# Last expert stage: router choice and gates made in two halves of the tiles, the first block's gates of two experts loaded alone

## Reference, cut to the stage that changes

The program is a chain of a depthwise convolution with attention, a convolution, linear attention, a top-2 SwiGLU expert layer, causal attention and a last top-2 GELU expert layer. Only the last layer is touched by the changed code paths. There are 4096 tokens (`B * N`), 128 channels, 8 experts and a hidden size of 256.

## Time and profile before

| | before |
|---|---|
| median of 3 runs | 1129.46 us (1127.99 to 1132.74) |
| profiled execution | 1133.26 us, span 1131.5 us |
| PE busy | 887.4 us (78%) |
| DVE busy | 774.6 us (68%) |
| ACT busy | 592.8 us (52%) |
| mean granted TensorE clock | 0.89 of full speed |

### The profile page before, as it was taken

One profiled execution on the slowest core, in us unless ns is written; L12 is line 12 of the kernel. 1 busy time (PEld: TensorE's weight loads), 2 busy tenths in 40 slices (PEclk: granted clock), 3 DMA queues, 4 the chain that ended last, 5 costly groups with the idle time before them and its releaser, 6 DMA issues. The chain is left out here.

```text
span 1131.5 us, 20106 instructions
## 1 busy us (share of the span) xinstructions
PE 887.4 (78%) x6569; PEld 705.0 (62%) x6570; DVE 774.6 (68%) x1839; ACT 592.8 (52%) x1274; POOL 270.9 (24%) x290
## 2 busy tenths in 40 slices
PE   3499999958175369999913688897989668999998
PEld 2377977836164269999912456565666446777775
DVE  3465667686926946666616577786868647889887
ACT  0044443434426445554502655666767557888885
POOL 1395000032300064444157772411000000000000
PEclk8799999969586569999966899898999788999999
DMA  9703000000001045565414854432430014443330
GB/s 383 309 7 113 8 0 0 1 0 1 1 1 74 1 113 152 153 151 148 119 49 126 213 156 116 111 100 77 111 75 2 1 39 125 124 109 83 93 83 19
DMA packets 57467, 100.44 MB, mean 89 GB/s; under 512 B 7730, under 2 KB 29250, under 8 KB 55992
## 3 DMA queue, kind: packets, MB, share of 16 engines
q1 hardware_dynamic: 52856, 90.30, 27.6%
q0 software_dynamic: 4544, 9.32, 3.6%
HBM read 81.76 MB, written 17.83 MB: 88 GB/s over the span
## 5 line engine op out<-in xcount | busy, mean ns | idle before, releaser
L2260 DVE TENSOR_REDUCE f_neg_max<-psum 128x1 f32<-128x128 f32 (+7 forms) x128 | 95.9, 751 | 24.6 <-PE psum L2071 23.7
L2356 ACT ACTIVATE f_prob<-psum,f_neg_max 128x128 f32<-128x128 f32 (+7 forms) x128 | 95.0, 743 | 31.3 <-DVE f_neg_max L2260 29.8
L1788 DVE TENSOR_TENSOR e_weighted_lo<-e_weighted,e_weighted_hi 128x512 fp32r<-128x512 f32 x128 | 88.5, 691 | 23.3 <-ACT e_weighted_hi L1722 17.4
L1716 ACT ACTIVATE e_hid<-psum,f_b 128x512 f32<-128x512 f32 x128 | 87.6, 690 | 31.5 <-PE psum L90 29.6
L1401 POOL DMA_INDIRECT e_x_in<-x_rows,e_gather_from x78 | 74.3, 952 | 109.9 <-PE psum L1423 56.8
L2085 PE MATMUL psum<-ident,f_prob 128*128 128x128 f32 x576 | 90.4, 286 | 12.1 <-DVE f_probT L2266 7.1
L1784 DVE TENSOR_TENSOR e_weighted<-e_hid,e_gate_all 128x512 f32<-128x512 f32 x128 | 87.6, 685 | 10.1 <-DMA e_gate_all<-gate_rows 10.1
L1722 ACT CAST e_weighted_hi<-e_weighted 128x512 fp32r<-128x512 f32 x128 | 78.4, 612 | 7.7 <-DVE e_weighted L1784 7.7
L1479 ACT ACTIVATE e_gate<-psum 128x256 f32<-128x256 f32 (+1 forms) x117 | 44.8, 383 | 71.3 <-PE psum L90 71.2
L2069 PE MATMUL psum<-f_k,f_q 128*128 128x512 f32 (+2 forms) x192 | 68.9, 418 | 14.7 <-DMA f_q<-qk_parts 14.7
L1514 DVE TENSOR_TENSOR e_hidT<-e_gate,psum 128x256 f32<-128x256 f32 (+1 forms) x117 | 48.8, 417 | 39.4 <-ACT e_gate L1479 39.0
(11 more groups left out here) (408 smaller groups left out, 2315.3 us busy)
## 6 DMA issues: line engine op xcount, KB each, us to landing
e_gate_all<-gate_rows SPq DMA_DIRECT2D x16, 1024.0 KB, 9.1
e_w_raw<-in_w SPq DMA_DIRECT2D x78, 171.0 KB
conv_xs<-in_x_rows SPq DMA_DIRECT2D x8, 1152.0 KB, 20.2
qk_parts<-y SPq DMA_DIRECT2D x32, 256.0 KB, 4.5
f_q<-qk_parts SPq DMA_DIRECT2D x32, 256.0 KB, 5.5
f_k<-qk_parts SPq DMA_DIRECT2D x20, 256.0 KB, 6.1
y_rows<-y SPq DMA_DIRECT2D x39, 128.0 KB
conv_taps<-in_taps SPq DMA_DIRECT2D x8, 512.0 KB, 20.7
```

Source lines behind the costliest of these rows:

```text
L1716: s.activation(hid[n % HID][:], ps[:, n % 4], ACT.Gelu, bias=k.f1_b[:, n:n + 1]).then_inc(hid_taken, 1)
L1788: v.tensor_tensor(w_lo[n % RING], weighted[n % RING][:], w_hi[n % RING].bitcast(F32), ALU.subtract).then_inc(lo_ready, 1)
L2260: v.tensor_reduce(neg_max[:, n:n + 1], sc(n), AX.X, ALU.max, negate=True).then_inc(max_ready, 1)
L2356: s.activation(prob[n % 4][:, 0:(n // HEADS + 1) * P], sc(n), ACT.Exp, bias=neg_max[:, n:n + 1], accum_out=total[:, n:n + 1]).then_inc(pro ...
```

```diff
--- before.py
+++ after.py
@@ -1111,7 +1111,8 @@
         act.wait_ge(self.centred, self.past + 1)
         s.activation(flat2(self.prob), flat2(self.logit), ACT.Exp).then_inc(self.exped, 1)
 
-    def vector(self, dve):
+    def vector(self, dve, half_done=None):
         v = self.k.nc.vector
         logit, prob, top, tot, inv = self.logit, self.prob, self.top, self.tot, self.inv
         over = lambda t: t.unsqueeze(2).to_broadcast([P, TILES, E])
@@ -1132,14 +1133,8 @@
         dve.wait_ge(self.chain, 5 * self.past + 4)
         v.tensor_tensor(prob[:], prob[:], over(inv[:]), ALU.mult).then_inc(self.chain, 1)
         dve.wait_ge(self.chain, 5 * self.past + 5)
-        for i in range(TILES):
-            v.max(top[:, i], prob[:, i]).then_inc(self.topped, 1)
-        for i in range(TILES):
-            dve.wait_ge(self.topped, TILES * self.past + i + 1)
-            v.max_index(self.places[:, i], top[:, i], prob[:, i]).then_inc(self.found, 1)
-        dve.wait_ge(self.found, TILES * self.past + TILES)
-        v.tensor_copy(flat2(self.ids), flat2(self.places)).then_inc(self.floated, 1)
         if self.swiglu:
+            self.choose(dve, slice(0, TILES), 1)
             v.tensor_tensor(tot[:], top[:, :, 0], top[:, :, 1], ALU.add).then_inc(self.weighed, 1)
             dve.wait_ge(self.weighed, 4 * self.past + 1)
             v.tensor_scalar(tot[:], tot[:], 1e-9, None, ALU.add).then_inc(self.weighed, 1)
@@ -1148,10 +1143,27 @@
             dve.wait_ge(self.weighed, 4 * self.past + 3)
             v.tensor_tensor(self.weight[:], top[:, :, 0:2], inv[:].unsqueeze(2).to_broadcast([P, TILES, 2]),
                             ALU.mult).then_inc(self.weighed, 1)
-        else:
-            v.tensor_copy(self.weight[:], top[:, :, 0:2]).then_inc(self.weighed, 4)
-        dve.wait_ge(self.floated, self.past + 1)
-        dve.wait_ge(self.weighed, 4 * self.past + 4)
+            dve.wait_ge(self.floated, self.past + 1)
+            dve.wait_ge(self.weighed, 4 * self.past + 4)
+            return
+        for half in range(2):
+            some = slice(half * TILES // 2, half * TILES // 2 + TILES // 2)
+            self.choose(dve, some, half + 1)
+            v.tensor_copy(self.weight[:, some], top[:, some, 0:2]).then_inc(self.weighed, 1)
+            dve.wait_ge(self.floated, self.past + half + 1)
+            dve.wait_ge(self.weighed, 4 * self.past + half + 1)
+            half_done(half, some)
+    def choose(self, dve, some, part):
+        v = self.k.nc.vector
+        each = range(some.start, some.stop)
+        for i in each:
+            v.max(self.top[:, i], self.prob[:, i]).then_inc(self.topped, 1)
+        for i in each:
+            dve.wait_ge(self.topped, TILES * self.past + i + 1)
+            v.max_index(self.places[:, i], self.top[:, i], self.prob[:, i]).then_inc(self.found, 1)
+        dve.wait_ge(self.found, TILES * self.past + some.stop)
+        v.tensor_copy(self.ids[:, some], self.places[:, some]).then_inc(self.floated, 1)
 
 
 PAIRS = 2 * B * N
@@ -1592,6 +1604,7 @@
         w_lo = [sb(f"weighted_lo{i}", [P, T], F32R)[:] for i in range(RING)]
         yT = sb("yT", [P, T])
         picked, gated, g_turned, g_taken = sem("picked"), sem("gated"), sem("g_turned"), sem("g_taken")
+        first_loaded = [sem(f"first_loaded{e}") for e in range(2)]
         g_stored, g_loaded = sem("g_stored"), [[sem(f"g_loaded{i}{h}") for h in range(2)] for i in range(2)]
         hid_ready, hid_taken, multiplied = sem("hid_ready"), sem("hid_taken"), sem("multiplied")
         hi_ready, lo_ready, used = sem("hi_ready"), sem("lo_ready"), sem("used")
@@ -1624,11 +1637,19 @@
         with nc.Block() as block:
             @block.sync
             def _(sp):
+                def load_some(i, parity, some, loaded):
+                    rows = gate_rows[some, i * T:i * T + T].unsqueeze(0).to_broadcast([P, some.stop - some.start, T])
+                    sp.dma_start(gate_all[parity][:, some], rows).then_inc(loaded, 16)
                 def load(i, parity):
-                    for h in range(2):
-                        some = slice(h * E // 2, h * E // 2 + E // 2)
-                        rows = gate_rows[some, i * T:i * T + T].unsqueeze(0).to_broadcast([P, E // 2, T])
-                        sp.dma_start(gate_all[parity][:, some], rows).then_inc(g_loaded[parity][h], 16)
+                    if i == 0:
+                        for e in range(2):
+                            load_some(i, parity, slice(e, e + 1), first_loaded[e])
+                        load_some(i, parity, slice(2, E // 2), g_loaded[parity][0])
+                    else:
+                        load_some(i, parity, slice(0, E // 2), g_loaded[parity][0])
+                    load_some(i, parity, slice(E // 2, E), g_loaded[parity][1])
 
                 for i in range(BLOCKS):
                     sp.wait_ge(g_taken, i + 1)
@@ -1679,7 +1700,7 @@
                         pe.wait_ge(y_taken, i - 1)
                     if first and n < BLOCKS:
                         if n == 0:
-                            pe.wait_ge(gated, 3)
+                            pe.wait_ge(gated, 4)
                         turn_gates(BLOCKS + n, G_T[0:2 * E], gates_split.bitcast(F32))
                     pe.wait_ge(lo_ready, i * PER + n + 1)
                     e, c = divmod(n, NC)
@@ -1690,6 +1711,7 @@
                         tok = bass.ds(i * T, T)
                         if first:
                             pe.wait_ge(g_taken, 2 * BLOCKS)
+                            pe.wait_ge(picked, 10)
                         t.matmul(YT[parity], b2_hi[:], gT_split[:, tok], start=False, stop=False)
                         t.matmul(YT[parity], b2_lo[:], gT_split[0:E, tok], start=False, stop=True).then_inc(y_ready, 1)
                     if ahead(i, n, AHEAD):
@@ -1697,8 +1719,8 @@
 
                 for n in range(AHEAD):
                     up(0, n)
-                pe.wait_ge(gated, 1)
                 for g in range(BLOCKS):
+                    pe.wait_ge(gated, 2 * g // BLOCKS + 1)
                     turn_gates(g, G_T[0:E], gates)
                 steps(pe.Fori, body)
                 pe.wait_ge(y_taken, BLOCKS)
@@ -1754,28 +1776,34 @@
             @block.vector
             def _(dve):
                 v = nc.vector
-                r.vector(dve)
-                over = lambda t: t.unsqueeze(2).to_broadcast([P, TILES, E])
-                ids8 = k.expert_ids[:].unsqueeze(1).to_broadcast([P, TILES, E])
-                v.tensor_tensor(gates[:], ids8, over(r.ids[:, :, 0]), ALU.is_equal).then_inc(picked, 1)
-                v.tensor_tensor(pick[:], ids8, over(r.ids[:, :, 1]), ALU.is_equal).then_inc(picked, 1)
+                def make_gates(half, some):
+                    over = lambda t: t.unsqueeze(2).to_broadcast([P, TILES // 2, E])
+                    ids8 = k.expert_ids[:].unsqueeze(1).to_broadcast([P, TILES // 2, E])
+                    v.tensor_tensor(gates[:, some], ids8, over(r.ids[:, some, 0]), ALU.is_equal).then_inc(picked, 1)
+                    v.tensor_tensor(pick[:, some], ids8, over(r.ids[:, some, 1]), ALU.is_equal).then_inc(picked, 1)
+                    dve.wait_ge(picked, half * 4 + 2)
+                    v.tensor_tensor(gates[:, some], gates[:, some], over(r.weight[:, some, 0]), ALU.mult).then_inc(picked, 1)
+                    v.tensor_tensor(pick[:, some], pick[:, some], over(r.weight[:, some, 1]), ALU.mult).then_inc(picked, 1)
+                    dve.wait_ge(picked, half * 4 + 4)
+                    v.tensor_tensor(gates[:, some], gates[:, some], pick[:, some], ALU.add).then_inc(gated, 1)
+                r.vector(dve, make_gates)
                 v.tensor_copy(b2_hi[:], k.f2_b[:]).then_inc(picked, 1)
-                dve.wait_ge(picked, 3)
-                v.tensor_tensor(gates[:], gates[:], over(r.weight[:, :, 0]), ALU.mult).then_inc(picked, 1)
-                v.tensor_tensor(pick[:], pick[:], over(r.weight[:, :, 1]), ALU.mult).then_inc(picked, 1)
+                dve.wait_ge(picked, 9)
                 v.tensor_tensor(b2_lo[:], k.f2_b[0:E], b2_hi[0:E].bitcast(F32), ALU.subtract).then_inc(picked, 1)
-                dve.wait_ge(picked, 6)
-                v.tensor_tensor(gates[:], gates[:], pick[:], ALU.add).then_inc(gated, 1)
-                dve.wait_ge(gated, 1)
+                dve.wait_ge(gated, 2)
                 v.tensor_copy(gates_split[:, :, 0:E], gates[:]).then_inc(gated, 1)
-                dve.wait_ge(gated, 2)
+                dve.wait_ge(gated, 3)
                 v.tensor_tensor(gates_split[:, :, E:], gates[:], gates_split[:, :, 0:E].bitcast(F32),
                                 ALU.subtract).then_inc(gated, 1)
 
                 def weigh(i, parity, n):
                     e, c = divmod(n, NC)
-                    if c == 0 and e in (0, E // 2):
+                    first = isinstance(i, int) and i == 0
+                    if first and c == 0 and e < 2:
+                        dve.wait_ge(first_loaded[e], 16)
```

(1 more changed line is left out.)

## The result

| | before | after |
|---|---|---|
| median of 8 runs | 1128.30 us (1122.63 to 1132.74) | 1122.45 us (1118.70 to 1124.22) |
| ratio to before | 1 | 0.9938, 95% interval 0.9918 to 0.9958 |
| span of the profiled execution | 1131.5 us | 1120.5 us |
| PE / DVE / ACT busy | 887.4 / 774.6 / 592.8 us | 882.8 / 774.5 / 593.2 us |

The ratio stands for a gain of 7.0 us, with an interval of 4.7 to 9.3 us; the two medians differ by 5.85 us. The two spans differ by 11.0 us, which is more than the change did. The first `max` of the last stage starts at 914.25 us before and at 911.58 after, and all that lies ahead of it is the same code. So 2.67 us of the 11.0 are spread of earlier stages, and the stage itself has to be measured from its own first `max`.

The account below looks back on a forecast made before the run. The prediction took a serial head, and after it TensorE, to set the end of the last stage. It counted 6.6 us for the head and 0.3 us for the clock, giving 1122.6 us, range 1119.5 to 1126.2 us.

Parts of the forecast that it names:

- Half a choice: Last stage's head: choosing for 16 tiles takes 3.3 us, first half of gates ready at 919.4 us, first load starts at 922.5.
- The load: First load in the head: a transfer of 256 KB needs 5.5 us to land, so expert 0 is there by 926 to 928 us.
- the case that would have left 4.4 us: Head: the load of 256 KB takes as long as that of 1 MB; 4.4 us left, within 0.5%.
- What ends last: Head: ScalarE's copies of turned blocks end last, moving its first high part from 935.3 to about 928.7 us, 6.6 us sooner.
- The clock: As the products begin: a shorter idle time may lift TensorE's clock earlier, counted as 0.3 us.
- The slower case: First block: four small loads bring later experts late, TensorE loses some 9 us at clock 0.54; about 1132 us, chance 0.04.

## Why the prediction was right, and where it was off

The main cause: the time up to the first product of the last stage was a serial chain, and it became 7.06 us shorter (22.50 to 15.44 us from the router's first `max` to the first product that uses the gates; this stretch is called the head here), because the first store and load start after half of the choice and because the first weighing waits for 256 KB instead of 1 MB. Another 1.3 us came from TensorE's clock in the first block, the stretch from that product to the block's bias product. The kernel went from 1128.30 to 1122.45 us, with a ratio of 0.9938 (0.9918 to 0.9958); 1122.6 us was forecast, and faster by over 0.5% was the likeliest case, with 0.62. The interval stands for 0.42 to 0.82%, so a gain of over 0.5% is likely and not certain. What lies behind the first block took 165.45 us before and 165.46 after.

- **Half a choice.** The prediction had the first half of the gates ready 5.1 us after the first `max`, the second 10.3 us, and the first load started 8.2 us after it. The trace has 5.2, 10.3 and 7.9 us. With the choice made in halves and the load left as before, the load starts at 7.9 instead of 12.7 us, and the stage is 5.2 us shorter.
- **The load.** It was priced by another stage's transfer of 256 KB, which took 5.5 us. Expert 0's gates landed 3.3 to 3.9 us after their issue, those of four experts after 7.1 to 7.7 us. With the load split alone the stage is 5.7 us shorter. The price was too high by 1.6 us or more, and it cost the forecast nothing, since another engine ended later. That a small load would take as long as a large one, the case that would have left 4.4 us, did not occur. If the time of a load grows evenly with its size, two sizes give an estimate of the constant part: 3.33 - (7.06 - 3.33) / 3 = 2.1 us from the runs with the load split alone and with the idle time filled, or by the profiles of before and after 3.87 - (7.68 - 3.87) / 3 = 2.6 us. The Trainium skill, page "DMA: Bandwidth & Descriptors", section "Anatomy of one DMA — SWDGE (gpsimd) path", puts the fixed cost of a DMA that GpSimd issues at about 2.0 us. The loads here are issued by SyncE, and their 2.1 and 2.6 us are near it. By the estimate most of a load of 256 KB is already its constant part, and cutting it further could gain no more than about 1.3 us; no run here did so.
- **What ends last.** The prediction said that ScalarE's copies of the turned gates would set the first high part (the first split of weighed values on ScalarE), 14.45 us after the first `max`, 6.6 us sooner than before. It came at 14.1 us, 7.0 us sooner (21.10 before), directly behind the last copy, while the weighing that it needs was over at about 12.5 us. The weighing itself started 8.6 us sooner, and 1.6 us of that were lost to the copies. They do not set that time alone: from the last gates to the first high part the chain holds 2.49 us of TensorE's turns, for the most part at a clock of 0.50, and 1.15 us of the copies. When the turns and copies of two blocks were moved out of the way, the first product came 1.46 us sooner. That also says for the most part why the parts don't add. In the head they give 4.38 and 5.30 us each alone and 7.06 us together, 2.6 us less than their sum: about 1.6 us is that with both the chain runs into the turns and copies, and about 1.1 us is that the load took 7.12 and 3.33 us in the two single changes and 7.68 and 3.87 us in the kernels before and after.
- **The clock, the step that was mis-sized.** The prediction counted 0.3 us for a higher clock of TensorE; it was 1.3 us. In the kernel before, TensorE had idled since about 931.1 us, and the granted clock was 0.50 (the 1.2 GHz level) as the products began and 0.64 over their first 4 us. In the changed kernel it was 1.00 (2.4 GHz) from the first product. The first block took 26.20 us before and 24.87 after. With nothing but useless transposes put into that idle time of the kernel before, the clock was 1.00 and the block took 24.89 us. The rows bear the size out: 4 us at 0.64 instead of 1.00 are 4 x 0.36 = 1.4 us of full-speed work. The prediction had a row of the kernel before with a clock of 0.54 over the 4 us from 936 to 940 us and should have asked what the change does to the idle time ahead of it. The Trainium skill, page "TensorE: Matmul & The Clock Gate", section "What's actually happening", says that the gate has a half-rate and a full-rate setting by how busy the array has been. The traces agree on the two levels, 0.50 and 1.00, and filling the idle time did bring the higher one. But the length of the last wait does not settle it: with the load split alone TensorE waited 1.25 us ahead of the first product and the clock behind it was 1.00, and with the turns of two blocks moved out of the head it waited 1.24 us and the clock was 0.57 over 4 us. Ahead of the wait it had turned gates for over 6.55 us in the first of these and for 2.45 us in the second. Each level is that of one profile; how often a kernel begins at it, and that the work ahead of the wait decides it, is not shown.
- **The slower case**, TensorE starved by later experts that come late, with 1132 us, did not occur: all waits of VectorE's weighing for loads in the changed kernel are 0.4 us together, and its first block took 24.87 us, against 24.89 us with the two loads of before and the clock up.

Head and clock are 8.38 us in the stage's own trace; the forecast sum was 6.6 + 0.3 = 6.9 us, 0.5 us too small for the head and 1.0 us for the clock. That the forecast time came within 0.2 us of the median is luck: it was counted down from a median of three runs, 1129.46 us, and the eight runs of the kernel before had 1128.30. The ratio stands for 7.0 us, with 4.7 to 9.3 us as its interval, so the whole time is too coarse to tell 6.9 from 8.4; only the trace of the stage shows that the clock was undersized.

## What to carry to other kernels

Where a stage begins with a serial chain, write down when each of its branches would end if the others were free: cutting the longest gains only down to the second, and here it was a run of turns and copies, most of which nobody needed yet. Then look at the granted clock on both sides of TensorE's wait, since a change of the wait, or of the work ahead of it, can also decide at which level the work behind it begins. Taking work out of the head can lose this again: with the turns and copies of two blocks moved behind the first product the time up to that product was 1.46 us shorter, but the first block ran 2.47 us longer, in part at clock 0.57, and the stage as a whole was 0.99 us longer.

## What the runs showed of the hardware that was not expected

- A TensorE that is recorded as busy is not one at full clock. Before its first product the kernel before turned gates without a pause at a clock of 0.50. These two stretches of its trace (columns: PE, PEld, DVE, ACT, POOL, PEclk, DMA, GB/s) lie in the turning and in the idle time that follows:

```profile
925.00:927.00 2.00, 2.00 (x12) 0.89 (x9) 0.00 (x0) 1.44 (x3) 0.00 (x0) 0.50 0.08 16
...
931.00:933.00 2.00, 0.08 (x1) 0.00 (x0) 0.00 (x0) 0.00 (x0) 0.00 (x0) 0.95 0.49 165
```

  The clock came up near the end of the turning (0.90 over 929 to 931 us) and was up while TensorE idled. So the clock during a wait is not yet that of the work behind it. With the choice in halves and the load as before it was 0.92 in the 2 us ahead of the first product, and 0.61 over the 4 us behind it:

```profile
924.74:926.74 2.00, 0.01 (x1) 0.01 (x1) 1.92 (x4) 1.22 (x2) 0.00 (x0) 0.92 0.92 222
926.74:930.74 4.00, 4.00 (x13) 2.96 (x14) 2.95 (x5) 1.66 (x3) 0.00 (x0) 0.61 0.56 146
```

- The same code took unlike times from one execution to the next, and not in this stage: the first `max` of the last stage started between 907.67 and 914.25 us in six profiles in which all that lies ahead of it is unchanged, a spread of 6.6 us, against 0.03 us for the last 165 us. A whole time can't resolve a change of 1 us here; a stage's own trace can.
